# First-round taps ahead of the sums, and blanking spread between the experts' stores

### What is the reference?

```python
q = conv3x3(x, Wq)
k = conv3x3(x, Wk)
v = conv3x3(x, Wv)
att = softmax(einsum('nchw,mchw->nmhw', q, k) / sqrt(C), axis=1)   # over the 16 images, per pixel
virt = einsum('nmhw,mchw->nchw', att, v)
virt = relu(normalise(virt) * gamma + beta)
x = x + conv3x3(virt, Wc)
...
t = t + attention(layernorm(t))          # tokens, 8 search heads x 2 retrieval heads
...
for e in range(8):                       # 8 experts, top 2 of each token
    h = silu(xt @ W1[e]) @ W2[e]
    out = out + cw[:, e:e + 1] * h
```

### What was edited?

The blanking DMAs are no longer issued in one run: two come ahead of the stores, and one behind each second piece. In round 0 ScalarE and VectorE make the taps of keys (`n = 1`) before the sums of the queries (`j = 0`), and the taps of values before the sums of the keys. The work itself is the same.

```diff
@@ -192,13 +192,20 @@
             sp.dma_start(w_raw[:, 0], w_c).then_inc(w_loaded[4], 16)
             sp.wait_ge(blank_steps, 2)
             blank_rows = blank[:, :, :].rearrange("p j f -> p (j f)")
-            for first, n in [(e * CAP, CAP // CH) for e in range(NE)] + [(NE * CAP, SPARE)]:
+
+            def blank_expert(e):
+                first, n = (e * CAP, CAP // CH) if e < NE else (NE * CAP, SPARE)
                 dst = x_slots[first:first + n * CH].rearrange("(k p j) f -> p k (j f)", p=P, j=G)
                 sp.dma_start(dst, blank_rows.unsqueeze(1).broadcast_to([P, n, G * ROW])).then_inc(blanked, 16)
+
+            blank_expert(0)
+            blank_expert(1)
             for n in range(2 * NE):
                 store_expert(n)
                 if n + 2 < 2 * NE:
                     load_expert(n + 2)
+                if n % 2 == 1 and 2 + n // 2 <= NE:
+                    blank_expert(2 + n // 2)
             sp.wait_ge(y_ready, 6 * NS)
             sp.dma_start(resid[:, :], x_cnhw).then_inc(resid_loaded, 16)
             for stored in e_stored:
@@ -343,14 +350,13 @@
             mix_high(0, 2)
             nc.scalar.activation(u_h[:, 0, 3], taps(0, 2), ACT.Copy).then_inc(u_high, 1)
             mix_high(0, 3)
-            keep_one(0, 0)
             for n in (1, 2):
                 outer_high(n)
                 middle_high(n)
-                keep_one(0, n)
-                if n == 1:
-                    mix_high(1, 0)
-                    mix_high(1, 1)
+                keep_one(0, n - 1)
+            mix_high(1, 0)
+            mix_high(1, 1)
+            keep_one(0, 2)
             mix_high(1, 2)
             mix_high(1, 3)
             exponent(0)
@@ -490,16 +496,14 @@
             dve.wait_ge(u_high, 3)
             nc.vector.tensor_tensor(u_l[:, 0, 3], taps(0, 2), f32(u_h[:, 0, 3]), ALU.subtract).then_inc(u_ready, 1)
             mix_low(0, 3)
-            mixed_halves(0, 0)
-            even_rows(0, 0)
             middle(1)
-            odd_rows(0, 0)
             outer_low(1)
             middle_low(1)
+            gather(0, 0)
             middle(2)
-            gather(0, 1)
             outer_low(2)
             middle_low(2)
+            gather(0, 1)
             for t in range(4):
                 mix_low(1, t)
             dve.wait_ge(mask_steps, 3)
```

### What did one profiled run look like?

One profiled execution on the slowest core, in us unless ns is written; L12 is line 12 of the kernel. 1 busy time (PEld: TensorE's weight loads), 2 busy tenths in 40 slices (PEclk: granted clock), 3 DMA queues, 4 the chain that ended last, 5 costly groups with the idle time before them and its releaser, 6 DMA issues. The chain is left out here.

```text
span 734.2 us, 11236 instructions
## 1 busy us (share of the span) xinstructions
PE 608.4 (83%) x3562; PEld 525.7 (72%) x3562; DVE 476.2 (65%) x1240; ACT 308.3 (42%) x619; POOL 264.9 (36%) x296
## 2 busy tenths in 40 slices
PE   5699999738789999989798997987519999999920
PEld 4488888626588898879697897887407888888810
DVE  4686784755548687867677686675525677767725
ACT  3231221232345353524434352333108788877800
POOL 3051454566000101221414122045540666766660
PEclk9999999959889999999999898886558999999975
DMA  8999545520440404050413204000029777777109
GB/s 257 379 365 356 166 143 173 183 89 1 143 144 9 137 16 129 9 166 1 144 30 106 69 19 155 1 30 31 29 84 332 230 244 235 244 248 246 56 6 341
DMA packets 56376, 105.48 MB, mean 144 GB/s; under 512 B 8872, under 2 KB 21817, under 8 KB 56192
## 3 DMA queue, kind: packets, MB, share of 16 engines
q1 hardware_dynamic: 51328, 96.24, 39.8%
q0 software_dynamic: 4992, 8.54, 3.3%
HBM read 58.15 MB, written 48.42 MB: 145 GB/s over the span
## 5 line engine op out<-in xcount | busy, mean ns | idle before, releaser
L1568 PE MATMUL bank<-rvx,s_expd 128*128 128x96 f32 x1024 | 144.3, 290 | 11.6 <-ACT s_expd L1020 6.0
L1568 PEld LDWEIGHTS bank<-rvx,s_expd 128*128 128x128 f32 x1024 | 137.0, 208 | 15.4 <-ACT s_expd L1020 7.9
L1020 ACT ACTIVATE s_expd<-bank 128x512 f32<-128x512 f32 x128 | 75.7, 598 | 129.9 <-PE bank L1552 116.1
L1215 DVE TENSOR_REDUCE s_max<-bank 128x2 f32<-128x512 f32 x128 | 87.3, 689 | 59.9 <-PE bank L1531 45.8
L1873 POOL DMA_INDIRECT y_slots<-virt,pad_l x92 | 97.3, 1058 | 70.8 <-issue 39.1
L905 POOL TENSOR_TENSOR ln_rstd<-ln_var,power 128x4 f32<-128x4 f32 x17 | 17.4, 1024 | 203.0 <-DVE ln_var L1191 203.0
L936 POOL DMA_INDIRECT x_slots<-rows,slot_of x64 | 62.7, 979 | 66.6 <-DVE rows L1343 42.8
L1912 DVE TENSOR_TENSOR k_stack<-virt,k_stack 128x512 fp32r<-128x512 f32 x92 | 63.5, 690 | 29.5 <-ACT k_stack L1892 23.4
L53 PE MATMUL bank<-pad_h,u_h 128*128 128x512 f32 x144 | 60.4, 420 | 14.9 <-DVE pad_l L395 8.5
L1552 PE MATMUL bank<-q_stack,k_stack 100*128 100x256 f32 x256 | 63.0, 330 | 5.2 <-DVE q_stack L1233 5.2
L1892 ACT ACTIVATE k_stack<-virt 128x512 fp32r<-128x512 f32 x92 | 58.2, 632 | 10.3 <-PE bank L55 5.7
(11 more groups left out here) (251 smaller groups left out, 1229.7 us busy)
## 6 DMA issues: line engine op xcount, KB each, us to landing
x_slots<-blank SPq DMA_DIRECT2D x8, 2112.0 KB, 20.8
pad_h<-w_split SPq DMA_DIRECT2D x23, 512.0 KB
q_stack<-w_split SPq DMA_DIRECT2D x23, 512.0 KB
qk_rows<-qk SPq DMA_DIRECT2D x16, 512.0 KB
k_stack<-qk_rows SPq DMA_DIRECT2D x96, 64.0 KB, 2.2
q_stack<-qk_rows SPq DMA_DIRECT2D x48, 128.0 KB, 2.4
pad_l<-x_slots SPq DMA_DIRECT2D x23, 264.0 KB
e_raw<-in_w SPq DMA_DIRECT2D x16, 256.0 KB, 3.0
```

The lines of the kernel that those rows point to most:

```text
L1020: nc.scalar.activation(expd[:, s % 2].rearrange("p a i -> p (a i)"), ps_st[s % 2][:, :], ACT.Exp).then_inc(exp_done, 1)
L1215: nc.vector.tensor_reduce(s_max[:, :, s], ps_s[s % 2][:, :].rearrange("p (a j) -> p a j", a=2), AX.X, ALU.max).then_inc(max_done, 1)
L1568: last = pe.matmul(ps_pv[s // 4][:, at:at + RVW], expd[:, s % 2, a, i * P:(i + 1) * P], rvx[:, ring, 2 * b + a, :], start=(a == 0), stop=( ...
```

### What were the times without the change?

| | |
|---|---|
| time, median of 3 | 741.74 us (739.41 to 748.74) |
| profiled execution | 736.16 us, span 734.2 us |
| TensorE busy | 608.4 us (83%) |
| VectorE, ScalarE, GpSimd busy | 476.2, 308.3, 264.9 us |
| granted TensorE clock, 20 to 25 us and 25 to 30 us | 0.94 and 0.72 |
| DMA moved, 30 to 35 us | 387 GB/s |
| GpSimd's last two row mixes for round 3 start | 92.77 us |

### What happened to the run time?

The kernel now needs 1.6% more time.

| | before | after |
|---|---|---|
| time, median of 10 runs | 740.91 us | 751.59 us (746.39 to 756.78) |
| ratio to before | 1 | 1.0163, 95% interval 1.0119 to 1.0207 |
| profiled execution, its span | 736.16, 734.2 us | 748.08, 746.2 us |
| VectorE's last statistics of the first stage end | 149.03 us | 140.34 us |
| first work behind the stage's end | 149.34 us | 160.88 us |

The kernel became about 1.6% slower, 11 to 12 us. The last two lines of the table place the loss: the first stage ends 11.5 us later, and in these two executions everything behind it takes as long as before. TensorE, ScalarE and VectorE finish their part of that stage 8.7 us earlier and then stand idle.

What follows compares the result with a forecast made beforehand. SyncE's late stores were taken to end the first stage: last store at 143.1 - 10.5 + 23 = 155.6 us, landed near 159, stage about 10 us later, 8 to 9 us at the end. Predicted 750 us, range 737 to 758.

Steps and rivals of the forecast that it cites:

- That the taps, made first, would be ready and TensorE's gaps close: Round 0: taps ready near 18 and 24 us, ahead of their products; convolution about 8 us earlier, VectorE's end 149 to 141.
- The 1.8 us put down to the slow clock: After TensorE's first gap, granted clock averaging 0.72 from 25 to 30 us was said to cost about 1.8 us more.
- That GpSimd's row mixes for round 3 are released by VectorE, paced by TensorE, and move about 10 us at most: GpSimd reaches the sixth split only after the last round's mixes, which can move about 10 us earlier, no more.
- The start of the late chain: The last store's sum, 143.1 - 10.5 + 23 = 155.6 us, takes 10.5 us off for an earlier start.
- The price of a blank, 4.5 to 5 us, five of them 23 us: Between the last ten stores, each of five blanks holds back the store behind it by that much; 23 us in the sum.
- The rival, blanks that drain within waits at 2 us each: Blanks drain within existing waits; stage ends near 145 us, time 737 us; no chance of its own given.
- That the queue serves in order, and so a store waits: SyncE's queue: a store behind the nine blanks, issued by 66.6 us, releases its load only at 74.86 us.
- The last step, a stage 10 us later and a time 8 to 9 us longer: What follows the first stage is a serial chain, so its delay of about 10 us reaches the end, taken as 8 to 9.

### Why was the prediction right, and where it was off?

The prediction was 750 us against 741, by a first stage that ends 10 us later. "Blanks" are the nine DMAs that write blank rows to the experts' input list, "pieces" the 16 pieces of the experts' weights that are loaded, split by GpSimd and stored. Measured were 751.59 us, ratio 1.0163 (1.0119 to 1.0207), and a stage's end 11.5 us later (149.34 to 160.88 us).

**The main cause.** Five of the nine blanks, 2.16 MB each (the last 1.89), are now written between the last ten pieces of the experts' weights, and that chain of load, split and store ends the stage. From the store of the sixth piece to that of the last it takes 67.7 us instead of 45.3. The sixth store comes 12.4 us earlier, the way from there is 22.5 us longer, and the last store lies 7.7 us ahead of the stage's end instead of 6.3: 11.5 us later in all. With only the blanks spread it took 67.1 us and the kernel 759.01 us, ratio 1.0273. With the same blanks moved ahead of the late pieces and the taps as in the change, the stage ended at 145.86 us, 15.0 us earlier than in the changed kernel, and the kernel took 738.30 us. With 1.05 MB more behind each of the five the stage ended 13.6 us later than in the changed kernel, 2.7 us for each.

**That the taps, made first, would be ready and TensorE's gaps close**: right but for a rest. The gaps of 3.74 and 2.59 us became 0.88 us and nothing, the granted clock from 20 to 40 us rose from 0.91 to 1.00, and VectorE's last statistics ended at 140.34 us, where 141 was predicted. The 1.8 us put down to the slow clock do not come out of its one row: 0.72 over 5 us is a loss of 1.4 us. Over 20 to 40 us, at 0.91, it is 1.8 us. The gaps and this clock give 7.3 of the 8.7 us gained, and where the rest comes from is not shown.

**That GpSimd's row mixes for round 3 are released by VectorE, paced by TensorE, and move about 10 us at most**: this step missed in part. In the kernel before, the mixes also waited for GpSimd itself. It made them from 89.54 us, right behind its fifth piece, which the nine blanks had kept late, and ScalarE already stood for them. GpSimd's and ScalarE's timelines in the kernel before:

```profile
89.54 2.54 POOL L243 TENSOR_TENSOR resid<-x_raw 128x512 f32<-128x512 f32 x2
90.86 0.63 ACT L305 ACTIVATE pad_h<-resid 128x512 fp32r<-128x512 f32 x1 [7.28 <-POOL resid L243]
```

With the taps alone moved, ScalarE waited 15.83 us there and VectorE's statistics ended at 152.6 us, so the kernel took 743.62 us, ratio 1.0053 (1.0004 to 1.0101). With these mixes also put ahead of the third piece, VectorE's statistics ended at 141.8 us. In the changed kernel the blanks leave GpSimd's early pieces free, and then the mixes do wait for VectorE:

```profile
80.63 2.84 POOL L250 TENSOR_TENSOR resid<-x_raw 128x512 f32<-128x512 f32 x2 [14.86 <-DVE pad_l L401]
83.42 0.61 POOL L256 CAST e_high<-e_raw 128x512 fp32r<-128x512 f32 x1
```

The first line is the last two of the mixes, which started at 92.77 us in the kernel before, so they moved 12.1 us. The second is the sixth piece, split right behind them. So the two parts of the change are not two sums: the spread of the blanks is what lets the taps' gain through to 140.34 us, and the same spread keeps it from the end. The taps alone gave a ratio of 1.0053, the blanks alone 1.0273, and both together 1.0163.

**The start of the late chain**: the sixth store was forecast 10.5 us earlier and came 12.4 us earlier (97.81 to 85.44 us). The last store was forecast at 155.6 us and came at 153.15: 1.9 us earlier by the sixth store, and 0.5 us by the way from there, which was forecast at 68.3 us and took 67.7.

**The price of a blank, 4.5 to 5 us, five of them 23 us**: the sum was right, but by luck, as two errors offset each other. Between sixth and last store the way grew by 22.5 us, but only four blanks lie ahead of a store that a load waits for, so each cost 5.6 us. By an estimate that is about what 2.16 MB take, 5.5 us at the 390 GB/s that the DMA engines moved from 20 to 40 us in the kernel before. The 44.27 us for nine blanks, from which the price was read, were the time to issue them, and they were not all written by then. The fifth lengthened the tail from the last store to the next stage, from 5.3 us (measured with the blanks moved ahead) to 7.7 us. The prediction put this tail at 3.4 us, and the last store, 2.4 us early, made up for a part of that.

**The rival, blanks that drain within waits at 2 us each**: did not occur. In the kernel before, the DMA engines were busy 0.48 of the time from 75 to 110 us, which looks like room for them. But SyncE waited for a store to land at each step of the chain (34.2 us in 12 waits from 84 us on), so a blank issued just ahead of a store adds about its whole length to the step.

**That the queue serves in order, and so a store waits**: the store does wait, but one queue is not the whole mechanism. With the late blanks issued by ScalarE, in another queue, steps beside a blank still took 6.1 to 9.2 us against 4.5, and 4 to 5 us were lost for each blank, against 5.6. So most of the price is the DMA engines' time, which both queues share, and at most about 1.5 us of it is the place in the queue.

**The last step, a stage 10 us later and a time 8 to 9 us longer**: this discount had no row behind it. Behind the stage's end 584.9 and 585.3 us pass, so in the profiled executions the whole 11.5 us reach the end. The medians differ by 10.7 us, and the ratio makes it 12. In the profiled executions of the other kernels that part took from 584.0 to 597.1 us, so a difference of 1 or 2 us in one execution says nothing here.

### What carries over to other kernels?

A low DMA share over a stretch does not say that a large transfer fits there: in the kernel before, it was 0.48, and each blank put in cost 5.6 us. Look for a stretch where the issuing engine waits for a computation and not for a landing, and put it there in pieces that end before that wait does. In the changed kernel the blank issued at 62.95 us lay in such a stretch, in which SyncE then waited 12.4 us for GpSimd, and it did not hold back the sixth store. When one stage is ended by two chains within a microsecond of each other (here 149.34 us by VectorE, and by the stores an estimated 148.4, the last store's 143.06 and the tail of 5.3 measured with the blanks moved ahead), shortening one is worth no more than their distance, and what pays for it may come out of the other. An engine that serves both chains in program order ties them together, so time each half of such a change by itself.

### What did the runs show of the hardware?

SyncE's issue of one 2.16 MB transfer took 0.43 to 0.44 us where little was queued, and two in a run took 1.47 us. Four in a run took 14.13 us and nine 44.27 us, and the first half of a store behind those nine took 5.19 us for its issue alone. So with more than a few such transfers outstanding the issuing engine is held too, and with it whatever it was to do next.

A small store (two halves of 256 KB) was delayed by a 2.16 MB transfer in a different queue almost as much as by one in its own: by 4 to 5 us against 5.6.

With the taps alone moved, TensorE was idle for about 8 us between 85 and 95 us. Its granted clock was 0.95 from 85 to 90 us, 0.50 from 90 to 95 us and 0.53 from 95 to 100 us, where the engine was busy throughout, and 1.00 from 100 us on.
